# Row maxima of an attention block in two halves of the queries, with two rounding steps and the transposes reordered

**Profiler page.** How to read it: one execution, slowest core, us unless ns; L and a number is a source line. 1 busy time by engine, 2 the same in 40 slices (tenths; PEclk the granted TensorE clock), 3 DMA queues, 4 the chain that set the end, 5 groups by cost and what they waited for, 6 DMA issues and landing times. The chain is left out here.

```text
span 839.0 us, 11283 instructions
## 1 busy us (share of the span) xinstructions
PE 717.5 (86%) x4144; PEld 396.4 (47%) x4144; DVE 539.6 (64%) x768; ACT 359.9 (43%) x647; POOL 98.5 (12%) x107
## 2 busy tenths in 40 slices
PE   4680679895999886889989898999979999999995
PEld 3360132441333351322223445645868787888872
DVE  4578989949868769897254176445244646556484
ACT  3356013564534465434675324032235646455460
POOL 2514020110020101050101000210000000000004
PEclk9876597997999987999999799999989999999998
DMA  4016411046006036306900000290298999999945
GB/s 117 15 39 147 99 35 38 0 129 128 1 1 101 0 110 106 115 1 101 363 14 1 1 9 1 76 355 3 76 368 296 383 342 375 352 360 358 371 146 159
DMA packets 111457, 119.42 MB, mean 142 GB/s; under 512 B 59245, under 2 KB 103801, under 8 KB 111417
## 3 DMA queue, kind: packets, MB, share of 16 engines
q1 hardware_dynamic: 109401, 112.80, 43.0%
q0 software_dynamic: 2016, 6.10, 2.1%
HBM read 92.43 MB, written 13.86 MB: 127 GB/s over the span
## 5 line engine op out<-in xcount | busy, mean ns | idle before, releaser
L1301 ACT ACTIVATE prob_T<-S 128x512 f32<-128x512 f32 x192 | 104.6, 598 | 126.6 <-PE S L884 126.4
L1523 DVE SCALAR_TENSOR_TENSOR w_lo<-stage,w_hi 128x1536 f16<-128x1536 f32 x48 | 84.2, 1754 | 93.0 <-ACT w_hi L1273 93.0
L1499 DVE TENSOR_REDUCE row_max<-AUX 128x1 f32<-128x512 f32 x192 | 121.1, 683 | 23.8 <-PE AUX L866 23.4
L884 PE MATMUL S<-stack_q,stack_k 128*128 128x512 f16 x384 | 106.0, 400 | 12.2 <-ACT prob_T L1301 12.2
L866 PE MATMUL AUX<-stack_k,stack_q 128*128 128x512 f16 x192 | 73.9, 440 | 48.3 <-issue 25.9
L1273 ACT ACTIVATE w_hi<-stage 128x1536 f16<-128x1536 f32 x48 | 71.6, 1491 | 101.3 <-DMA stage<-in_L_ffn_W 97.5
L1414 DVE SCALAR_TENSOR_TENSOR conv<-image,taps,conv 128x1024 f32<-128x1024 f32 x72 | 98.6, 1370 | 15.3 <-ACT conv L1189 13.1
L884 PEld LDWEIGHTS S<-stack_q,stack_k 128*128 128x128 f16 x384 | 34.2, 101 | 92.6 <-ACT prob_T L1301 38.7
L1071 PE MATMUL S<-sx_T,w 128*128 128x128 f32 x576 | 69.0, 283 | 6.4 <-ACT sx_T L1346 6.3
L866 PEld LDWEIGHTS AUX<-stack_k,stack_q 128*128 128x128 f16 x192 | 17.7, 100 | 117.2 <-issue 55.9
L1071 PEld LDWEIGHTS S<-sx_T,w 128*128 128x128 f32 x576 | 67.6, 198 | 8.8 <-ACT sx_T L1346 8.7
(11 more groups left out here) (234 smaller groups left out, 1002.6 us busy)
## 6 DMA issues: line engine op xcount, KB each, us to landing
w<-in_L_ffn_W SPq DMA_DIRECT2D x48, 768.0 KB, 6.7
stage<-in_L_ffn_W SPq DMA_DIRECT2D x48, 768.0 KB, 10.8
rel_rows<-rel_or_w SPq DMA_DIRECT2D x12, 392.0 KB, 2.5
rel_or_w<-rel_rows SPq DMA_DIRECT2D x24, 128.0 KB, 3.1
b_s<-in_L_ffn_b SPq DMA_DIRECT2D x16, 192.0 KB, 9.1
slot_in<-bp_row SPq DMA_DIRECT2D x15, 192.0 KB, 6.6
normed_or_o<-slot_in SPq DMA_DIRECT2D x15, 192.0 KB, 9.9
slot_out<-normed_or_o POOLq DMA_DIRECT2D x14, 192.0 KB, 5.7
```

The source lines that it names most:

```text
L884: mm = nc.tensor.matmul(S[:, u % SB, :], k[:, r, t * P:(t + 1) * P], q[:, r, h * HALF:(h + 1) * HALF], start=(k is not stack_k2), stop=(k ...
L1301: nc.scalar.activation(prob_T[:, N % PROBS, j, :], S[:, u % SB, :], ACT.Exp).then_inc(probs_ready, 1)
L1499: nc.vector.tensor_reduce(row_max[:, r, t, h:h + 1], AUX[b][:, :], AX.X, ALU.max).then_inc(aux_done[b], 1)
L1523: nc.vector.scalar_tensor_tensor(to, src, W_SCALE, high, ALU.mult, ALU.subtract).then_inc(signal, 1)
```

**Old kernel.**

| | value |
|---|---|
| median of three runs | 835.25 us |
| profiled execution | 840.75 us, span 839.0 us |
| PE busy | 717.5 us (86%) |
| DVE (VectorE) busy | 539.6 us (64%) |
| ACT (ScalarE) busy | 359.9 us (43%) |
| POOL (GpSimd) busy | 98.5 us (12%) |
| row maxima, L1499 | 192 of 0.683 us, 91.8 to 394.1 us |
| exponentials, L1301 | 192 of 0.598 us, 139.7 to 467.2 us |

**Computes.**

```python
q, k, v = layer_norm(dwconv3x3(split(ln(x) @ w_qkv.T + b_qkv))) * g + b      # per head
attn = (q * scale) @ k.T + rel_h(q)[..., :, None] + rel_w(q)[..., None, :]   # 1024 x 1024 a head
o = softmax(attn) @ v + q
x = x + o @ w_proj.T + b_proj
p, routes = max, argmax of softmax(ln(x) @ Ws + bs)
expert(e, t) = gelu(t @ W1[e] + b1[e]) @ W2[e] + b2[e]
x = x + where(routes == 0, expert 0, p * expert(routes) + (1 - p) * expert 0)
```

**Modification.** The 64 maxima of a group are split by query tiles. The 32 of the first four tiles ("early") stay in the front, now in steps 20 to 31. The 32 of the last four ("late") move into the group's own window, steps 0 to 11, so the first group's late ones run in the first window and the last group's in the last window. VectorE interleaves the late reductions with the convolution taps of the next front. The second query stack has two buffers and is transposed in halves: first the half that the first 16 steps of a window read, then the half of the last 16. Projections and centrings move by 1 to 4 steps; the relative rows are rounded at step 13 and the keys at step 17 (before: keys 11, relative rows 12); the q1 stack is transposed ahead of k1. The low parts of group 0, which GpSimd computed, are computed by VectorE like those of the other groups, and the low part of q comes ahead of the statistics of k. In the last window the late halves are transposed after the loads of the first expert weights, and ScalarE's rounding of w2 at step 22 waits for them. The buffer "gelu" lies elsewhere.

```diff
-QKV_AT, CENTER_AT = (0, 2, 5), (3, 8, 19)
+QKV_AT, CENTER_AT = (0, 2, 7), (5, 12, 20)
 EARLY_AT = (23, 25)
-QT_AT, REL_AT, K_HI_AT, REL_HI_AT, MAX_AT = 6, (6, 7), 11, 12, 14
+QT_AT, REL_AT, REL_HI_AT, K_HI_AT = 8, (8, 9), 13, 17
+LATE_TO, EARLY_FROM = 12, 20
 PROJ_AT, TOKENS_AT = 21, 31
-CONV_CUT = 4
+CONV_CUT, V_CUT = 4, 5
 ROOT_STEPS = 3
-GAIN_AT, ROOT_AT = (3, 8), (22, 24)
+GAIN_AT, ROOT_AT = (5, 12), (22, 24)
 WEIGHTS_AT = (13, 14, 16, 22, 25, 26)
 OUT_LAST_AT = 3
-OUT_AT = 19
+OUT_AT = 21
 NEAR = H + RPT - 1
 REL_COLS = (NEAR + REL) * GH
 
 
-def max_jobs(n):
-
-    share = lambda i: i * 2 * NT * GH // (STEPS - MAX_AT)
-    return [divmod(i, 2 * NT) for i in range(share(n - MAX_AT), share(n - MAX_AT + 1))] if n >= MAX_AT else []
+def max_jobs(n, g, late):
+
+    first, last = (0, LATE_TO) if late else (EARLY_FROM, STEPS)
+    share = lambda i: i * NT * GH // (last - first)
+    if not (0 <= g < NG and first <= n < last):
+        return []
+    return [("max", i // NT, i % NT + NT * late, g) for i in range(share(n - first), share(n - first + 1))]
...
-    jobs = max_jobs(n)
+    jobs = max_jobs(n, g, 1) + max_jobs(n, g + 1, 0)
     cut = (len(jobs) + 1) // 2
-    return [("max", r, th, g) for r, th in (jobs[:cut] if i == 0 else jobs[cut:])]
+    return jobs[:cut] if i == 0 else jobs[cut:]
...
+            def turn_q2(g, h, r):
+
+                sp.wait_ge(max_ready, GH * (2 * g + h) + r + 1)
+                if g:
+
+                    sp.wait_ge(scores_full, 2 * (STEPS * (g - 1) + HALF_STEPS * (h + 1)))
+                t = slice(h * HT, (h + 1) * HT)
+                sp.dma_start_transpose(stack_q2[:, r, h * HALF:(h + 1) * HALF].rearrange("p (t c) -> p t c", c=P),
+                                       ts_q2[g % 2][:, r, t, :]).then_inc(turned["q2"][r], 16)
+
+            def turn_k2(g, r):
+                if g:
+
+                    sp.wait_ge(scores_full, 2 * (STEPS * (g - 1) + STEPS - GH + r + 1))
+                turn("k2", stack_k2, r)
...
+            def rows_turned(g):
+
+                for s in ("k1", "q1", "k2"):
                     for r in range(GH):
                         sp.wait_ge(turned[s][r], 16 * (g + 1))
+                for r in range(GH):
+                    sp.wait_ge(turned["q2"][r], 16 * (2 * g + 1))
 
...
 
                 if g > 1:
-                    all_turned(g - 2)
+                    rows_turned(g - 2)
                     sp.sem_inc(rows_free, 1)
+                    for r in range(GH - 1):
+                        turn_q2(g - 2, 1, r)
 
                 for t in range(0, NT, 2):
                     for i in range(2):
@@ -499,17 +523,19 @@
                         sp.dma_start(rel[a * W:(a + 1) * W, :, i * P:(i + 1) * P], rows[a]).then_inc(rel_landed, 16)
 
                 f, p = g - 1, (g - 1) % 2
-                sp.wait_ge(k_hi_written, g)
-                sp.wait_ge(one_hot_rows, 1)
+                if f:
+                    turn_q2(f - 1, 1, GH - 1)
                 if f >= 2:
 
                     sp.wait_ge(scores_full, 2 * STEPS * (f - 1))
-                for r in range(GH):
-                    turn("k1", stack_k1[p], r)
                 sp.wait_ge(q_lo_written, g)
                 sp.wait_ge(rel_hi_written, 2 * g)
                 for r in range(GH):
                     turn("q1", stack_q1[p], r)
+                sp.wait_ge(k_hi_written, g)
+                sp.wait_ge(one_hot_rows, 1)
+                for r in range(GH):
+                    turn("k1", stack_k1[p], r)
 
                 for ty in range(3):
...
-                for r in range(GH):
-                    if f:
-
-                        sp.wait_ge(scores_full, 2 * (STEPS * (f - 1) + STEPS - GH + r + 1))
-                    turn("k2", stack_k2, r)
-                    sp.wait_ge(max_ready, GH * f + r + 1)
-                    turn("q2", stack_q2, r)
-
-            all_turned(NG - 1)
+                if f == 0:
+                    for r in range(GH):
+                        turn_k2(f, r)
+                    for r in range(GH):
+                        turn_q2(f, 0, r)
+                else:
+                    for r in range(GH - 1):
+                        turn_q2(f, 0, r)
+                    for r in range(GH - 1):
+                        turn_k2(f, r)
+                    turn_q2(f, 0, GH - 1)
+                    turn_k2(f, GH - 1)
+
+            rows_turned(NG - 1)
             sp.sem_inc(rows_free, 1)
             sp.wait_ge(v_ready, NG)
             for j in range(3):
                 load_w1(sp, 0, j, 0)
             for j in range(3):
                 load_w2(sp, j, 0)
+
+            for r in range(GH):
+                turn_q2(NG - 1, 1, r)
+            for r in range(GH):
+                sp.wait_ge(turned["q2"][r], 16 * 2 * NG)
+            sp.sem_inc(late_rows_free, 1)
...
-                if g == 0 and n == MAX_AT:
-
-                    lows(pool, 0)
...
-                    for s in ("k2", "q2"):
-                        pe.wait_ge(turned[s][r], 16 * (g + 1))
+                    pe.wait_ge(turned["k2"][r], 16 * (g + 1))
+                if kp == 0:
+                    pe.wait_ge(turned["q2"][r], 16 * (2 * g + h + 1))
...
-                        maxima(g + 1, n, 0)
                     elif n == 0:
                         pe.wait_ge(w_loaded, 16 * (NG + 1))
                     elif n <= KD:
@@ -959,14 +993,14 @@
                         for j in range(KD):
                             mm = nc.tensor.transpose(bank[:, j * P:(j + 1) * P], w_raw[:, j, c * P:(c + 1) * P], ident[:, :])
                         mm.then_inc(full, 1)
+                    maxima(g, n, 0)
                     M, quarter = divmod(STEPS * g + n, GH)
                     if M:
                         (values, sums)[quarter // 2](M - 1, quarter % 2)
-                    if g < NG - 1:
-                        maxima(g + 1, n, 1)
-                    elif PROJ_AT <= n < PROJ_AT + HT:
+                    maxima(g, n, 1)
...
+            made = [0]
+
+            def maxima(window, n):
+
+                jobs = [j for i in range(n) for j in max_half(window, i, 0) + max_half(window, i, 1)]
+                for job in jobs[made[0]:]:
+                    r, th, g = job[1:]
+                    t, h = divmod(th, 2)
+                    b, c = at(job)
+                    dve.wait_ge(aux_full[b], c + 1)
+                    nc.vector.tensor_reduce(row_max[:, r, t, h:h + 1], AUX[b][:, :], AX.X, ALU.max).then_inc(aux_done[b], 1)
+                    if th % NT == NT - 1:
+
+                        for i in range(AUXS):
+                            b, c = at(("max", r, th - i, g))
+                            dve.wait_ge(aux_done[b], c + 1)
+                        ts = slice(t + 1 - HT, t + 1)
+                        step(nc.vector.tensor_reduce(row_max1[:, r, ts], row_max[:, r, ts, :], AX.X, ALU.max))
+                        nc.vector.tensor_scalar(ts_q2[g % 2][:, r, ts, 3 * HD:3 * HD + 1], row_max1[:, r, ts].unsqueeze(2), -1.0, None,
+                                                ALU.mult).then_inc(max_ready, 1)
+                made[0] = max(made[0], len(jobs))
...
+                    if until:
+                        maxima(g - 1, since + (until - since) * (k + 1 - first) // (last - first))
...
+                    if ty < 2:
+                        maxima(g - 1, CENTER_AT[ty] + h)
...
-                convolve(0, g)
-
-                cut = CONV_CUT if g < 2 else 1
+                made[0] = 0
+                convolve(0, g, 1, TAPS, 0, CENTER_AT[0])
+
+                cut = 1 if g else CONV_CUT
+                convolve(1, g, 1, cut)
                 if g >= 2:
                     for part in range(4):
+                        maxima(g - 1, CENTER_AT[0] + part // 2)
                         epilogue(2 * (g - 2) + 1, part)
-                else:
-                    convolve(1, g, 1, cut)
                 statistics(0, g)
                 normalise(0, g)
-                convolve(1, g, cut)
+                maxima(g - 1, QT_AT)
+                convolve(1, g, cut, TAPS, CENTER_AT[0] + 1, CENTER_AT[1])
+                dve.wait_ge(q_hi_written, g + 1)
+                low(dve, ts_q1[:, :, :, 0:HD], cent[0][:, :, :, :], ts_q1[:, :, :, 3 * HD:P]).then_inc(q_lo_written, 1)
+                convolve(2, g, 1, V_CUT)
                 statistics(1, g)
                 normalise(1, g)
-                dve.wait_ge(q_hi_written, g + 1)
-                low(dve, ts_q1[:, :, :, 0:HD], cent[0][:, :, :, :], ts_q1[:, :, :, 3 * HD:P]).then_inc(q_lo_written, 1)
-                convolve(2, g)
-                if g:
-                    lows(dve, g)
-
-                for n in range(MAX_AT, STEPS):
-                    for r, th in max_jobs(n):
-                        t, h = divmod(th, 2)
-                        b, c = at(("max", r, th, g))
-                        dve.wait_ge(aux_full[b], c + 1)
```

(16 more changed lines are left out.)

**Estimate beforehand.** VectorE was taken to set the pace until about 395 us, TensorE afterwards. Terms of -15 us (start of attention), -12 us (next two windows) and +9 us (last window) summed to -18 us, giving 817 us, between 802 and 834.

**Outcome.** Run time went down by 1.7%.

The changed kernel takes 824.25 us, median of five runs (821.46 to 825.09), against 835.88 us for the kernel before in the same comparison. The medians lie 11.6 us apart; the ratio on record for the comparison is 0.983 (95% interval 0.981 to 0.986), which is about 14 us. The profiled execution took 821.46 us, span 819.9 us, the quickest of the five, while the profiled execution before (840.75 us) was slower than all five of the kernel before. The two traces therefore show more gain (19.1 us of span) than the medians do.

The account below looks back on a forecast made before the run.

Parts of the forecast that it names:

- The start of attention: Before the first exponential: 32 fewer reductions take 19 us off VectorE, GpSimd's low parts add 4 us; net -15 us.
- The first two windows: Late reductions between convolution taps fill VectorE's idle time (25 and 21 us): 6 us from each window, -12 us together.
- The last window: Paced by TensorE (74.3 busy of 80 us), it receives 32 more score matmuls: at most 14 us, taken as +9 us.
- The feared outcome: Late maxima and a longer chain cost 10 us in each of two windows: +14 us, 849 us; chance of slower 0.12.
- the forecast sum of -18 us: Whole kernel: -15 - 12 + 9 us, with what comes after 475 us starting that much earlier, 817 us.

**Why the time came out within the range, and where the reasoning was wrong.**

The forecast was 817 us, within 802 to 834; measured were 824.25 us. The kernel takes 0.983 (0.981 to 0.986) of the time before.

The main cause of this 1.7% is a pair of steps inside the reordering. VectorE now does four convolution taps of v ahead of the statistics of the keys, in time that it used to wait for ScalarE's squares. And the query stack is rounded and transposed ahead of the keys, so that the maxima can start when VectorE gets to them. The prediction had no term for the order of the transposes.

- With keys first again, in the rounding and in the transposes, the changed kernel took 0.996 (0.994 to 0.999) instead of 0.983. With all maxima ahead of their window and all else as changed, keys first took 0.994 (0.992 to 0.996) and q first 0.982 (0.977 to 0.986). Either way q first brings about 10 us.
- The new order of VectorE brings nothing alone: 0.994 with it and 0.995 (0.992 to 0.998) without, keys first in both. In the first window VectorE's waits for squares fell from 16.1 to 9.8 us, and those for score tiles rose from 4.6 to 9.6 us. With q first these fell to 4.5 us, and VectorE's idle time from 22.0 to 17.6 us. In the second window it fell from 17.4 to 11.6 us.
- The later step numbers alone, set into the kernel before, give the 0.995. Starting the maxima at step 20 alone gives 1.001.

One window shows it. In the first one of the changed kernel the four q transposes are issued at 184.6 us and the four of the keys at 193.9 us, 5.4 us each, so only one run of four is left once the keys are there. The first early maximum comes at 199.0 us, with VectorE at work until then. With the transposes alone swapped, the two runs follow each other from 196.4 to 207.3 us, and VectorE waits 4.3 us for the first score tile. That kernel took 1.000 (0.997 to 1.003), more than with the rounding swapped too, because there the keys' transposes begin earlier, at 191.0 us.

**The halves were taken for the source of the gain: wrong.** With all 64 maxima of each group back ahead of their window, and all else as changed, the kernel took 0.982, no more than with the halves. The prediction had 32 reductions leave the stretch ahead of the first window (15 us, net of the low parts), 32 more fall to the last window (9 us), and 6 us won in each window between by better filling. Against the kernel with whole maxima, the halves save 21.7 us ahead (19 forecast for the reductions alone) and cost 6.9 us in the last window. But they cost 5.8 and 7.0 us in the first two windows, where filling was to win 12, and only 2.0 us are left. Both kernels do 64 reductions in each of these windows and VectorE is busy only 1.5 and 0.7 us more. Its idle time is 4.3 and 6.4 us longer: the late reductions do fill waits for squares (9.8 to 3.5 us and 5.1 to 2.5 us), but they wait for score tiles (4.5 to 15.5 us and 1.7 to 12.5 us). The prediction put this second wait at nothing.

**The start of attention: right in kind, sized too small.** Forecast -15 us, measured -26.5 us (139.7 to 113.2 us). The stretch from the first reduction to the first exponential went from 47.9 to 26.8 us (-21), against 19 forecast. The first reduction was to come 4 us later, for the low parts that VectorE takes over, and came 5.4 us earlier (91.8 to 86.4 us). Four taps of v now fill a wait of 4.9 us that VectorE had for ScalarE's squares. The three low-part operations cost VectorE 5.1 us, not 4, as two of them take 1.92 us each and not 1.22. But GpSimd's had slowed eight taps of v from 10.5 to 16.6 us, which the forecast did not count. With the low parts back on GpSimd the kernel took 0.980 (0.975 to 0.985), so this exchange is even.

**The first two windows: wrong in size.** Forecast -12 us from better filling, measured -2.7 and +1.7 us. Two effects of opposite sign were missed: with the maxima whole, q first shortens these windows by 4.3 and 5.8 us, and the halves make them 5.8 and 7.0 us longer again. VectorE's idle time is 21.9 of 124.3 us in the first window after, 25.9 of 127.0 us before.

**The last window: right.** Forecast +9 us for 32 more score matmuls on a busy TensorE, measured +8.6 us, with a granted clock of 1.00 in both. With the last group's late maxima returned to the second window, the last one is 6.9 us shorter (at a clock of 0.98; kernels without late maxima there take 74.7 us at 0.98 and 73.0 us at 1.00), the second is 17.5 us longer, and the kernel takes 0.992 (0.989 to 0.994). Once the others are halved, the last group's late maxima are well placed in a window where VectorE has time (28 of 73 us busy before, 50 of 82 us after).

**The feared outcome.** The 10 us that late maxima might add to each window are there in part (5.8 and 7.0 us), and were paid for by the earlier start and by q first.

So the forecast sum of -18 us and the -19 us of the two traces agree by luck, by errors that cancel: 11.5 us too little ahead of the attention, 11 us too much in the windows. The medians differ by 11.6 us. The traces do not show where the rest of the difference between -19 and this lies, as what follows the last exponential varies by up to 6 us between traces of kernels that share it.

What stays open: q first was not tried in the kernel before on its own. Its trace has no wait at the head of the maxima that q first could remove (the low parts end at 206.1 us, the first reduction starts at 206.05 us), so little is to be expected of it there; this is an inference from the trace, not a run. The mean granted TensorE clock of the two windows is also higher with q first and whole maxima, 0.98 and 0.97 against 0.96 and 0.93. How much of the gain runs through the clock was not separated, though the shorter idle time of VectorE is as long as the gain in both windows. Why the late reductions wait for their score tiles was not tested either.

**What to carry to other kernels.**

Where a matmul needs two operands that a queue delivers in order, put the operand first whose input is ready first, both in the rounding that feeds it and in the queue. Undoing only the queue's half of it was worse here (1.000) than undoing both (0.996). Filling a wait of the engine that sets the pace pays only if it does not run into the next wait: here 6.3 us of waits for squares came back as 5.0 us of waits for score tiles until the transposes were reordered too. Moving work from a start-up stretch into a steady stage that the same engine paces only moves the time: 20.6 us saved ahead cost 21.4 us in the first window. Compare the stage after with the stage before, not only the moment when it starts.

**What the runs showed of the hardware that was not expected.**

GpSimd's two-input operations on large tensors in SBUF slow VectorE's taps beside them. GpSimd and VectorE's taps in the kernel before, two timelines and the line's own view (min/median/max in ns):

```profile
76.35 2.20 POOL L373 TENSOR_TENSOR ts_k<-cent,ts_k 128x1024 f16<-128x1024 f32 x1 [6.92 <-ACT ts_k L1159]
78.52 7.03 POOL L373 TENSOR_TENSOR ts_q<-rel_or_w,ts_q 128x1024 f16<-128x1024 f32 x2
```

```profile
75.29 16.63 DVE L1414 SCALAR_TENSOR_TENSOR conv<-image,taps,conv 128x1024 f32<-128x1024 f32 x8
```

```profile
L1414 DVE SCALAR_TENSOR_TENSOR conv<-image,taps,conv x8: 1279/1285/3466, 75.3 to 90.6; 128x1024 f32<-128x1024 f32 x8
```

A tap of 1.285 us stretched to as much as 3.466 us under a GpSimd operation, and eight took 16.6 instead of 10.5 us. Three GpSimd operations stretched exactly three taps. The longest one as an example, with the GpSimd operation under it:

```profile
79.67 3.47 DVE L1414 SCALAR_TENSOR_TENSOR conv<-image,taps,conv 128x1024 f32<-128x1024 f32 x1
78.52 3.54 POOL L373 TENSOR_TENSOR ts_q<-rel_or_w,ts_q 128x1024 f16<-128x1024 f32 x1
```

The GpSimd operation ends at 82.06 us and the tap at 83.14 us, 1.08 us later, and so it is with the other two (78.55 and 79.64 us, 85.55 and 86.63 us): the tap looks as if most of its work waited for GpSimd's to end. GpSimd is held up too: with its operations back in the changed kernel, the one that began beside a tap took 3.54 us, and the same operation after the last tap 2.57 us. GpSimd's MEMSETs, which read nothing, did not slow the taps: in that run three of them lie within 39.36 to 41.6 us, beside four taps that took 5.12 us from 39.70 us. With the operations on GpSimd again in the changed kernel, the longest tap was 3.024 us. This agrees with the Trainium skill, page "GPSIMD Engine Reference", section "Specifications", which says that the SBUF interfaces are shared with VectorE and that an instruction with two SBUF inputs contends; a tap reads two tensors in SBUF, image and conv.
